# Rotary embedding of keys and queries in bf16 from SBUF, in a decoder layer

**Profile.** How to read it: one execution, slowest core, us unless ns; L and a number is a source line. 1 busy time by engine, 2 the same in 40 slices (tenths; PEclk the granted TensorE clock), 3 DMA queues, 4 the chain that set the end, 5 groups by cost and what they waited for, 6 DMA issues and landing times.

```text
span 2528.5 us, 23269 instructions; the slowest of 8 cores (2505.3 to 2528.5 us)
## 1 busy us (share of the span) xinstructions
PE 1758.4 (70%) x8336; PEld 803.5 (32%) x8336; DVE 653.0 (26%) x1550; ACT 558.7 (22%) x757; POOL 186.9 (7%) x208
## 2 busy tenths in 40 slices
PE   0566646655656655653977888888888887696966
PEld 0233313322323333321433333333333333242422
DVE  0233345554444434430221111111111110202112
ACT  2243232214554555542440000000000000000000
POOL 1110000000000000000001111111111101011011
PEclk9888868875666677666998999999999998897978
DMA  8992121000000000017429756765665636464462
GB/s 151 112 145 75 41 76 39 29 0 1 1 1 1 1 1 1 1 27 196 145 100 84 67 54 63 67 60 57 67 67 52 65 34 120 88 92 108 59 124 59
DMA packets 271186, 159.95 MB, mean 63 GB/s; under 512 B 234464, under 2 KB 256992, under 8 KB 264416
## 3 DMA queue, kind: packets, MB, share of 16 engines
q0 software_dynamic: 259264, 102.77, 33.4%
q1 hardware_dynamic: 11808, 55.69, 7.2%
HBM read 227.65 MB, written 16.78 MB: 97 GB/s over the span
## 4 chain that ended last, share of the span: by engine, by line
PE 61%; DVE 13%; DMA 9%; issue 8%; ACT 7%; DVEq 1%; ACTq 0%; POOL 0%; POOLq 0%; SPq 0%
PE ps L834 26%; PE ps L889 12%; PE ps L380 6%; PE ps L502 5%; PE ps L767 4%; PE ps L701 3%; PE ps L605 3%; DVE a_PT L676 3%; ACT s_prow L635 3%; DMA out<-d_outst 2%; DMA a_stwao<-w_ao 2%; ACT a_PT L680 2%; PE ps L665 2%; DMA d_wdbf<-wq_down_t 2%; DVE s_junk L534 2%
## 5 line engine op out<-in xcount | busy, mean ns | idle before, releaser
L834 PE MATMUL ps<-a_x2lt,b_WgT 128*128 128x512 bf16 x1408 | 351.9, 414 | 106.4 <-DVE b_WgT L823 106.4
L889 PE MATMUL ps<-d_wdsl,b_guT 128*128 128x512 bf16 x1408 | 326.0, 394 | 90.2 <-DVE d_outst L911 59.3
L834 PE MATMUL ps<-a_x2lt,b_WuT 128*128 128x512 bf16 x1408 | 311.1, 379 | 0.0
L834 PEld LDWEIGHTS ps<-a_x2lt,b_WgT 128*128 128x128 bf16 x1408 | 144.9, 105 | 313.2 <-issue 181.4
L889 PEld LDWEIGHTS ps<-d_wdsl,b_guT 128*128 128x128 bf16 x1408 | 140.9, 100 | 275.3 <-issue 121.5
L846 DVE SCALAR_TENSOR_TENSOR b_guT<-ps,s_sut,b_gsil 128x1024 bf16<-128x1024 f32 x44 | 56.5, 1284 | 639.4 <-PE ps L834 639.4
L380 PE MATMUL ps<-a_wakv,a_xlt 128*128 128x512 bf16 x512 | 146.5, 457 | 105.1 <-DVE a_xlt L333 72.0
L605 PE MATMUL ps<-a_KT,a_qT 128*128 128x512 bf16 (+1 forms) x320 | 124.4, 491 | 125.4 <-DVE a_PT L676 94.2
L843 ACT ACTIVATE b_gsil<-ps,s_sgt 128x1024 f32<-128x1024 f32 x44 | 49.0, 1114 | 685.1 <-PE ps L834 685.1
L834 PEld LDWEIGHTS ps<-a_x2lt,b_WuT 128*128 128x128 bf16 x1408 | 137.8, 98 | 166.1
L502 PE MATMUL ps<-a_waq,a_xlt 128*128 128x512 bf16 x512 | 123.0, 405 | 77.4 <-DVE a_xlt L333 77.4
(11 more groups left out here) (82 smaller groups left out, 1270.3 us busy)
## 6 DMA issues: line engine op xcount, KB each, us to landing
b_wgbf<-wq_gate_t POOLq DMA_DIRECT2D x44, 512.0 KB, 7.3
b_wubf<-wq_up_t POOLq DMA_DIRECT2D x44, 512.0 KB, 9.2
d_wdbf<-wq_down_t POOLq DMA_DIRECT2D x44, 512.0 KB, 5.4
a_xst<-x_kv SPq DMA_DIRECT2D x16, 1024.0 KB, 6.2
a_waq<-w_aq POOLq DMA_DIRECT2D x16, 512.0 KB, 7.0
a_xst<-x_own SPq DMA_DIRECT2D x8, 1024.0 KB, 5.1
a_stwao<-w_ao SPq DMA_DIRECT2D x8, 1024.0 KB, 5.6
a_xstb<-x_own SPq DMA_DIRECT2D x8, 1024.0 KB, 6.9
```

Of the source, the lines that this page charges most:

```text
L834: WT=WT, boff=boff: e.matmul(bank(seta + boff + piece), WT[rot].ap()[:, mc * 128:(mc + 1) * 128], x2lt.ap()[:, mc * 1024 + piece * 512: mc ...
L889: pr.op("T", lambda e, hc=hc, hh=hh, t=t, rot=rot: e.matmul(bank(t), guT.ap()[:, hc * 1024 + t * 128: hc * 1024 + (t + 1) * 128], wdsl[rot ...
```

**Old kernel.**

| | us |
|---|---|
| time, median of 2 (2529.91 to 2530.1) | 2530.01 |
| profiled execution | 2530.11 |
| its span (slowest core, core 5) | 2528.5 |
| TensorE busy | 1758.4 |
| VectorE busy | 653.0 |
| ScalarE busy | 558.7 |
| VectorE busy in the key stage, 77 to 312 us | 73.1 |
| VectorE busy in the query stage, 351 to 576 us | 121.7 |

**Task.**

```python
q = einsum('bim,ghmd->bghid', ln(x), w_aq); k = einsum('bim,gmd->bgid', ln(x), w_ak)
v = einsum('bim,gmd->bgid', ln(x), w_av)
# rope, on q and k: even, odd = the halves of the last axis
r_even = even * cos - odd * sin
r_odd  = even * sin + odd * cos
# then causal softmax attention, output projection, residual
x = x + attn(ln(x)); x = x + down(silu(gate(ln(x))) * up(ln(x)))
```

**Patch.** The cosine and sine tables become bf16. The projection result is first copied from PSUM to a bf16 tile in SBUF, and the two products, their sum and the temporaries are bf16 in SBUF. In the key stage a copy of 512 columns is added; in the query stage one copy of all four banks (2048 columns) is added, and the two halves of 1024 columns become one pass of 2048.

```diff
-    dck = nc.dram_tensor("tab_ck", [128, NT * 128], F32, kind="ExternalInput").ap()
+    dck = nc.dram_tensor("tab_ck", [128, NT * 128], BF16, kind="ExternalInput").ap()
...
+    qbf = at("a_qbf", 4, [128, 2048], BF16)
+    krw = [at(f"a_krw{i}", 8 + i, [128, 512], BF16) for i in range(2)]
...
-        kp = kvp[:, 0:512]
+        pr.op("V", lambda e, kvp=kvp, rot=rot: e.tensor_copy(
+            krw[rot].ap(), kvp[:, 0:512]),
+            reads=banks_r(b0, 1), writes=[r_krw[rot]])
+        kp = krw[rot].ap()
...
-        t1v = tt1.ap()[:, 0:512]
-        t2v = tt2.ap()[:, 0:512]
+        t1v = tt1.ap().bitcast(BF16)[:, 0:512]
+        t2v = tt2.ap().bitcast(BF16)[:, 0:512]
...
-        for hcol in (0, 1024):
-            qp = bank(0, 4)[:, hcol:hcol + 1024]
-            qswap = qp.rearrange("p (gh two half) -> p gh two half",
-                                 two=2, half=64)[:, :, ::-1, :]
-            pbr = banks_r(hcol // 512, 2)
...
+        pr.op("V", lambda e: e.tensor_copy(qbf.ap(), bank(0, 4)),
+              reads=banks_r(0, 4), writes=[r_qbf, r_tabs])
+        qp = qbf.ap()
+        qswap = qp.rearrange("p (gh two half) -> p gh two half",
+                             two=2, half=64)[:, :, ::-1, :]
+        t1v = tt1.ap().bitcast(BF16)
+        t2v = tt2.ap().bitcast(BF16)
...
+        pr.op("V", lambda e, qo=qo, t1v=t1v, t2v=t2v: e.tensor_tensor(
+            qo.ap(), t1v, t2v, ALU.add),
+            reads=[r_tt1, r_tt2], writes=[r_qo])
```

More of the change, by code:

```diff
@@ L131, in build_nc @@
     dsd = nc.dram_tensor("s_down_r", [1, M], F32, kind="ExternalInput").ap()
-    dck = nc.dram_tensor("tab_ck", [128, NT * 128], F32, kind="ExternalInput").ap()
-    dsk = nc.dram_tensor("tab_sk", [128, NT * 128], F32, kind="ExternalInput").ap()
-    dcq = nc.dram_tensor("tab_cq", [128, OWN * 128], F32, kind="ExternalInput").ap()
-    dsq = nc.dram_tensor("tab_sq", [128, OWN * 128], F32, kind="ExternalInput").ap()
+    dck = nc.dram_tensor("tab_ck", [128, NT * 128], BF16, kind="ExternalInput").ap()
+    dsk = nc.dram_tensor("tab_sk", [128, NT * 128], BF16, kind="ExternalInput").ap()
+    dcq = nc.dram_tensor("tab_cq", [128, OWN * 128], BF16, kind="ExternalInput").ap()
+    dsq = nc.dram_tensor("tab_sq", [128, OWN * 128], BF16, kind="ExternalInput").ap()
     dmask = nc.dram_tensor("masks", [128, OWN * 256], F32, kind="ExternalInput").ap()
@@ L166, in at @@
                                        offset=arena0 + int(off_kb * KB))
-    ck = at("a_ck", 0, [128, 2048], F32)
-    sk = at("a_sk", 8, [128, 2048], F32)
+    ck = at("a_ck", 0, [128, 2048], BF16)
+    sk = at("a_sk", 4, [128, 2048], BF16)
     KT = at("a_KT", 16, [128, 4 * 2048], BF16)
@@ L177, in build_nc @@
     ksq = xlt[0]
-    cq = at("a_cq", 0, [128, 1024], F32)
-    sq = at("a_sq", 4, [128, 1024], F32)
+    cq = at("a_cq", 0, [128, 1024], BF16)
+    sq = at("a_sq", 2, [128, 1024], BF16)
     masks = at("a_masks", 8, [128, 2048], F32)
@@ L240, in build_nc @@
     r_qrp, r_qrp2, r_tt1, r_tt2 = R(), R(), R(), R()
+    r_qbf = R()
+    r_krw = [R(), R()]
     r_x2lt, r_x2ln, r_x2ln1 = R(), R(), R()
@@ L391, in a1_kv @@
             "p (two half) -> p two half", two=2).unsqueeze(1).broadcast_to([128, G, 2, 64])
-        t1v = tt1.ap()[:, 0:512]
-        t2v = tt2.ap()[:, 0:512]
+        t1v = tt1.ap().bitcast(BF16)[:, 0:512]
+        t2v = tt2.ap().bitcast(BF16)[:, 0:512]
         kro = krp[rot].ap()
-        pr.op("V", lambda e, kp=kp, ckt=ckt, t1v=t1v: e.tensor_tensor(
+        pr.op("V", lambda e, kp=kp, ckt=ckt, t1v=t1v, rot=rot: e.tensor_tensor(
             t1v.rearrange("p (g two half) -> p g two half", two=2, half=64),
             kp.rearrange("p (g two half) -> p g two half", two=2, half=64), ckt, ALU.mult),
-            reads=banks_r(b0, 1) + [r_tabs], writes=[r_tt1])
-        pr.op("V", lambda e, kswap=kswap, skt=skt, t2v=t2v: e.tensor_tensor(
+            reads=[r_krw[rot], r_tabs], writes=[r_tt1])
+        pr.op("V", lambda e, kswap=kswap, skt=skt, t2v=t2v, rot=rot: e.tensor_tensor(
             t2v.rearrange("p (g two half) -> p g two half", two=2, half=64),
             kswap, skt, ALU.mult),
-            reads=banks_r(b0, 1) + [r_tabs], writes=[r_tt2])
+            reads=[r_krw[rot], r_tabs], writes=[r_tt2])
         pr.op("V", lambda e, t1v=t1v, t2v=t2v, kro=kro: e.tensor_tensor(
@@ L512, in a2q_rope @@
         cqt = cq.ap()[:, k * 128:(k + 1) * 128].rearrange(
-            "p (two half) -> p two half", two=2).unsqueeze(1).broadcast_to([128, 8, 2, 64])
+            "p (two half) -> p two half", two=2).unsqueeze(1).broadcast_to([128, HEADS, 2, 64])
         sqt = sq.ap()[:, k * 128:(k + 1) * 128].rearrange(
-            "p (two half) -> p two half", two=2).unsqueeze(1).broadcast_to([128, 8, 2, 64])
-        for hcol in (0, 1024):
-            qp = bank(0, 4)[:, hcol:hcol + 1024]
-            qswap = qp.rearrange("p (gh two half) -> p gh two half",
-                                 two=2, half=64)[:, :, ::-1, :]
-            pbr = banks_r(hcol // 512, 2)
[L521 to L532, removed]
@@ new lines, in a2q_rope @@
+            "p (two half) -> p two half", two=2).unsqueeze(1).broadcast_to([128, HEADS, 2, 64])
+        pr.op("V", lambda e: e.tensor_copy(qbf.ap(), bank(0, 4)),
[5 more added lines that the diff above has]
+        t2v = tt2.ap().bitcast(BF16)
+        pr.op("V", lambda e, qp=qp, cqt=cqt, t1v=t1v: e.tensor_tensor(
+            t1v.rearrange("p (gh two half) -> p gh two half", two=2, half=64),
+            qp.rearrange("p (gh two half) -> p gh two half", two=2, half=64),
+            cqt, ALU.mult),
+            reads=[r_qbf, r_tabs], writes=[r_tt1])
@@ L533, in a2q_rope @@
+        pr.op("V", lambda e, qswap=qswap, sqt=sqt, t2v=t2v: e.tensor_tensor(
+            t2v.rearrange("p (gh two half) -> p gh two half", two=2, half=64),
+            qswap, sqt, ALU.mult),
+            reads=[r_qbf, r_tabs], writes=[r_tt2])
+        pr.op("V", lambda e, qo=qo, t1v=t1v, t2v=t2v: e.tensor_tensor(
+            qo.ap(), t1v, t2v, ALU.add),
+            reads=[r_tt1, r_tt2], writes=[r_qo])
         for h in range(HEADS):
@@ L552, in build_nc @@
     pr.op("Y", lambda e: e.dma_start(masks.ap(), dmask),
-          writes=[r_masks, r_tabs], dma="DQ")
+          writes=[r_masks, r_tabs, r_krw[0], r_krw[1]], dma="DQ")
     a2q_load(1)
@@ L985, in _host_tables @@
         m1[:, k * 256 + 128:k * 256 + 256] = tri
-    _cache["tabs"] = (ck_t, sk_t, (cq0, sq0), (cq1, sq1), (m0, m1))
+    cast = lambda a: a.astype(ml_dtypes.bfloat16)
+    _cache["tabs"] = (cast(ck_t), cast(sk_t), (cast(cq0), cast(sq0)),
+                      (cast(cq1), cast(sq1)), (m0, m1))
     return _cache["tabs"]
```

**Predicted.** It took VectorE's tail in both rope stages, where TensorE stands idle, to bound the time: 2530 + 19.3 (query stage) + nothing (key stage) - 2 (head) = 2547 us, 8 in 10 between 2537 and 2556.

**Outcome.** New time over old: 1.0107, so slower.

The ratio of the changed kernel to the kernel before is 1.0107, 95% interval 1.0092 to 1.0121: 2530.01 x 1.0107 = 2557 us, 27 us slower (23 to 31). The medians of all executions, 2559.64 against 2530.01 us, include some disturbed ones; the ratio leaves those out.

A forecast was written before the change was run, and what follows sets the result against it.

The forecast's parts named there:

- The tail: Query stage, eight tiles: one copy of all four banks lengthens VectorE's tail from 3.79 to 6.20 us, +19.3 us in all.
- the sum: Whole kernel: 2530 + 19.3 - 2 = 2547 us, with no term for slower matmuls.
- The head: First 77 us, held by weight loads: tables shrink by 1 MB, at most -3 us, taken as -2.
- bf16 operations at two elements a cycle: Rope on VectorE: each bf16 operation over 2048 query columns takes 1.22 us; 512 columns sized by 0.41.
- the far-side case of 2586 us: Both stages: swapped or broadcast bf16 operands stay at one element a cycle; three operations cost 1.07 (query), 0.27 (key) more.
- The copies from f32 banks: Both stages: the query copy is sized by a 2.29 us reduction from the banks; the key cast takes 0.79 us.
- the case of no loss at 2530 us: Casts from banks take two elements a cycle: query stage +10.7, key stage -4.3, and the head gives 6.
- The key stage's tail: Key stage, sixteen tiles: first operation to value copy takes 2.00 us after the change against 2.01, so no change.

**Why the prediction was wrong.**

Predicted were 2547 us, between 2537 and 2556; measured were 2557, past the upper end. The direction was right, and so was the main cause; one term was left out and one small gain did not come.

**The main cause of the loss: the query rope lost its start under the matmuls.** Before, VectorE worked on the first 1024 columns of a query tile while TensorE still computed the other 1024. The change's one copy reads all four banks, so all of it comes after the last matmul. The tail, which is the part of the rope behind the matmuls, grew from 3.83 to 6.19 us in the mean of eight tiles, 18.9 us of the 27. The prediction had 19.3. Two runs show that it is this and not the copy or the types: with the same bf16 work in two halves of two banks each the kernel took as long as before (ratio 1.0001), and the f32 kernel with nothing changed but a first half that waits for all four banks was 38 us slower (ratio 1.0149).

**The step that failed: the sum left the matmuls at the time they had before.** It priced a longer tail at its own length alone, and gave no reason for putting its effect on the next matmuls at nothing. But a tile took 0.71 us more from the copy of its transposes to its tail (16.41 us in place of 15.70), 5.7 us in all. The cause is TensorE's clock. With the longer tail TensorE idles for longer before a tile's matmuls (12.4 us in place of 10.3, in one tile of each kernel), and the half clock (1.2 GHz) that begins in that idle time lasted 13.7 us in place of 10.2. Of it 4.7 us fell on that tile's matmuls, where it had been 2.9, and the granted clock in them fell from 0.91 to 0.85. With useless matmuls filling the tail, the clock was 1.00, the tiles took 14.23 us, and the changed kernel fell from 2557.3 to 2541.6 us. The f32 kernel whose first half waits for all banks had the longer stretch too (13.7 us and more), and a tile took 0.44 us more, so the longer wait brings it without any copy or bf16. Part of this was to be read in the trace of the kernel before: a granted clock of 0.91 in a tile's matmuls and of 0.69 from there to the next tile's said that each tile already started at half clock. That the stretch would last 13.7 us and not 10.2 could not be read there, and why it has these lengths stays open. The Trainium skill, "TensorE: Matmul & The Clock Gate", section "What's actually happening", says that half clock is the default and that activity releases it; the trace agrees, as in both kernels the slow pace of one load each 0.43 us stands at the start of every query tile and never at its end.

**The head.** The prediction took 2 us off the first 77 us for 1 MB less of tables. The queue moved 5.31 MB in place of 6.36, but the first projection matmul came at 76.3 us in the mean of the cores, before 75.9. In all the runs, four with bf16 key tables had 76.0 to 77.0 us and the two with f32 tables 75.3 and 75.9. The eight weight loads there follow one after another on a queue of their own and make up 89% of the chain of the first 80 us in the kernel before; less data on the other queue did not shorten them. Why the one does not give to the other was not tried.

**What held.** bf16 operations at two elements a cycle also with swapped and broadcast operands (1.22 us for 2048 columns, predicted 1.22; 0.42 for 512, predicted 0.41). So the far-side case of 2586 us, in which such operands ran at one element a cycle, did not come. Its sum was too high besides, as it charged three operations and the addition has no swapped or broadcast operand: two give about 2573 us. The copies from f32 banks ran at one element a cycle (2.29 and 0.69 us, predicted 2.29 and 0.68), so the case of no loss at 2530 us, in which they ran at two, did not come either; it also needed 6 us from the head, where the prediction itself allowed 3. The key stage's tail was 2.01 us where 2.00 was predicted; the change in the key stage alone gave a ratio of 1.0012 (0.9995 to 1.0029).

19.3 + 5.7 - 0 would have given 2555 us. The remaining 2 us are within the measurement's uncertainty (23 to 31 us slower).

**What to carry to other kernels.**

Before two passes are merged into one longer pass, look at which pieces of the input each of them waits for. A first half that runs under the producer is worth its whole length, here 8 x 3.8 us in the f32 kernel where only the wait was changed, and faster operations gave back too little: the changed kernel still lost 8 x 2.4 us. Cast once and compute in bf16 only where the casts cost less than the operations save: a 0.69 us cast against three operations of 512 columns that fell from 0.69 to 0.42 is a draw. And when a change alters how long TensorE idles between bursts, price the next burst too, by how much of the half-clock stretch is left when it begins, and not by the idle time alone.

**What the runs showed of the hardware that was not expected.**

The cost of a start at half clock did not follow the length of the idle time. A query tile's 64 matmuls took 15.70 us in the kernel before, 15.95 with the bf16 rope in two halves though its tail is 0.3 us shorter, 16.41 in the changed kernel, and 16.14 in the f32 kernel whose first half waits for all banks, which has the longest tail (7.63 us); against 14.23 where useless matmuls filled the tail. So each idle time cost 1.5 to 2.2 us a tile in the mean.

What it follows is where in the half-clock stretch the matmuls begin. The clock fell 4.4 to 6.1 us after a tile's last matmul. The stretch then lasted 10.2 us before and with the two bf16 halves, 13.7 us in the changed kernel, and 13.7 or 17.1 us in the f32 kernel that waits. The matmuls began 7.3 to 7.5, 6.6 to 6.9, 8.7 to 10.0 and 9.5 to 11.4 us into it. A tail that is a little shorter thus starts the matmuls earlier in the same stretch and can gain nothing: it took back the 2 us that the bf16 halves should have gained. And the length can change from one tile to the next with the same code and nearly the same idle time. With the change in the key stage alone, six query tiles had 10.2 us and the last one 13.7, which made it 17.22 us long where the others took 15.57 to 15.74. No run here shows what sets the length.
